# Two graph layers on one core: the first two row tiles' queries are formed in the first stage, and the last residual rows are loaded earlier

## The edit

Half of the projection weights `W` lies in a buffer that outlives stage one. When the last projection has used it, the queries of row tiles 0 and 1 are written there, at the end of the second convolution: TensorE forms them between turns 1 and 2 of the last block, after both parts of transposed block 0 are in. Stage two starts without its own first `q_pair`, `q_high` and `q_low`. The two last residual tiles get room of their own in `outT`, and their loads are issued together with those of the two before them, ahead of the loads of the second halves of the transposed blocks. The fourth tile of the last projection uses the PSUM bank of the first one again, so that the queries have a bank.

```diff
@@ convolutions: buffers and banks
-        W = sb("w_parts", [P, 2 * FT, 2, D], F32R)
+        W = [keep["Q"], sb("w_agg_parts", [P, FT, 2, D], F32R)]
...
-        tailP = [ps("tailP0"), ps("tailP1")]
-
-        tail_banks = [bank[:, 0:D] for bank in aggP + tailP]
+        tailP, firstQP = ps("tailP"), ps("first_qP")
+        qP = firstQP[:, :].rearrange("p (o n) -> p o n", o=FT)
+        q = W[0]
+
+        tail_banks = [bank[:, 0:D] for bank in (aggP[0], aggP[1], tailP, aggP[0])]
+        tail_xn = [xn[:, 0, :], xn[:, 1, :], outT[:, 0, 0:D], outT[:, 1, 0:D]]
@@ convolutions, sync
+            def last_x_load(k):
+
+                n = NT - TPB + k
+                if k < 2:
+                    sp.wait_ge(y_ready, n - 1)
+                load(tail_xn[k], x_rows, n).then_inc(rows_in[k % 2], 16)
+
             def xt_load(c, f):
...
-                sp.dma_start(XT[:, f, :, c * CH:(c + 1) * CH].bitcast(F32), x1T_dram[c, :, f, :, :]).then_inc(xt_in, 16)
+                sp.dma_start(XT[:, f, :, c * CH:(c + 1) * CH].bitcast(F32), x1T_dram[c, :, f, :, :])\
+                    .then_inc(xt_in if c else first_xt_in, 16)
...
                     if j == 14:
-                        x_load(e + 1, 0)
-                        x_load(e + 1, 1)
+                        for k in range(TPB):
+                            last_x_load(k)
             def finish(e):
                 for c in range(NB - 2):
                     xt_load(c, 1)
                 xt_load(NB - 2, 0)
                 xt_load(NB - 2, 1)
-                x_load(e, 2)
-                x_load(e, 3)
-                sp.wait_ge(xt_in, 16 * FT * (NB - 1))
+                sp.wait_ge(xt_in, 16 * FT * (NB - 2))
@@ convolutions, scalar (the same split in two for w2, and for both low parts on vector)
-                    copy(W[:, :, HI, :], w1_raw).then_inc(w_hi, 1)
+                    for i in range(2):
+                        copy(W[i][:, :, HI, :], w1_raw[:, FT * i:FT * i + FT, :]).then_inc(w_hi, 1)
@@ convolutions, scalar, finish
                 transposed_high(e, 0)
+                act.wait_ge(q_done, 1)
+                act.wait_ge(proj_done[2], NT)
+                copy(q[:, :, HI, :], qP).then_inc(q_hi, 1)
                 x1_store(2)
                 transposed_high(e, 1)
@@ convolutions, vector, finish
-                add_rows(e, 0, tail_banks[0])
+                add_rows(e, 0, tail_banks[0], tail_xn[0])
                 for k in range(1, TPB):
-                    add_rows(e, k, tail_banks[k])
+                    add_rows(e, k, tail_banks[k], tail_xn[k])
                     normalise(e, k - 1, tail_x1[k - 1] if k > 2 else None)
...
                 made_low(2, X, projP, e - 1, [1])
+                dve.wait_ge(q_hi, 1)
+                low(q[:, :, LO, :], qP, q[:, :, HI, :]).then_inc(q_lo, 1)
                 made_low(2, X, aggP, e)
@@ convolutions, tensor, finish
                 terms(2, of_agg).then_inc(proj_done[2], 1)
+                pe.wait_ge(y_ready, TPB * e + 1)
                 terms(3, of_src)
                 terms(3, of_agg).then_inc(proj_done[2], 1)
                 times_wa(e - 1)
-                for k in range(TPB):
-                    turn(e, k, tail_x1[k])
+                turn(e, 0, tail_x1[0])
+                turn(e, 1, tail_x1[1])
+                pe.wait_ge(first_xt_in, 16 * FT)
+                for o in range(FT):
+                    for f in range(FT):
+                        last = three(qP[:, o, :], lambda h: M[:, f, h, o * P:(o + 1) * P],
+                                     lambda h: XT[:, f, h, 0:2 * P], f == 0, f == FT - 1)
+                last.then_inc(q_done, 1)
+                turn(e, 2, tail_x1[2])
+                turn(e, 3, tail_x1[3])
                 times_wa(e, aggP)
@@ attention: q = keep["Q"]; the counts of q_done, q_hi and q_lo are one pair lower
-            q_high(0, 0)
-            q_high(0, 1)
             walk(act, step)
...
-            q_low(0, 0)
-            q_low(0, 1)
             mask_bias(0, 0, 0)
             walk(dve, step)
...
-                    if s == 0 or s == NC:
-                        pe.wait_ge(q_lo, 2 * k + u + 1)
+                    if (s == 0 or s == NC) and (not is_static(k) or k >= 1):
+                        pe.wait_ge(q_lo, 2 * k + u - 1)
...
-            q_pair(0)
             walk(pe, step)
@@ build
+            "Q": sb(ctx, "q", [P, FT, 2, 2 * P], F32R),
```

More of the change, by code:

```diff
@@ L125, in convolutions @@
         x1T_hi, x1T_lo, att_done = sem("x1T_hi"), sem("x1T_lo"), sem("att_done")
-        x1T_out, xt_in = sem("x1T_out"), sem("xt_in")
+        x1T_out, xt_in, first_xt_in = sem("x1T_out"), sem("xt_in"), sem("first_xt_in")
+        q_done, q_hi, q_lo = sem("first_q_done"), sem("first_q_hi"), sem("first_q_lo")
         def walk(eng, stream, epilogue1, epilogue2, finish):
@@ L231, in xt_load @@
                 sp.wait_ge(adj_used, 2 * STEPS * whole(2, NB - 1) + (2 * f + 1) * NB + c + 1)
-                sp.dma_start(XT[:, f, :, c * CH:(c + 1) * CH].bitcast(F32), x1T_dram[c, :, f, :, :]).then_inc(xt_in, 16)
+                sp.dma_start(XT[:, f, :, c * CH:(c + 1) * CH].bitcast(F32), x1T_dram[c, :, f, :, :])\
+                    .then_inc(xt_in if c else first_xt_in, 16)
             def epilogue2(e, j):
                 if is_static(e) and e == 0 and j == 2:
-                    sp.wait_ge(w_lo, 2)
+                    sp.wait_ge(w_lo, 4)
                     sp.wait_ge(outT_out[1], 16 * NB)
@@ L347, in epilogue1 @@
                     act.wait_ge(proj_done[1], 2 * NB)
-                    copy(W[:, :, HI, :], w2_raw).then_inc(w_hi, 1)
+                    for i in range(2):
+                        copy(W[i][:, :, HI, :], w2_raw[:, FT * i:FT * i + FT, :]).then_inc(w_hi, 1)
                 if j == 12:
@@ L438, in stream @@
                 if start and j == 12:
-                    dve.wait_ge(w_hi, 1)
-                    low(W[:, :, LO, :], w1_raw, W[:, :, HI, :]).then_inc(w_lo, 1)
+                    dve.wait_ge(w_hi, 2)
+                    for i in range(2):
+                        low(W[i][:, :, LO, :], w1_raw[:, FT * i:FT * i + FT, :], W[i][:, :, HI, :])\
+                            .then_inc(w_lo, 1)
                 if start and j == 3:
@@ L470, in epilogue1 @@
                 if is_static(e) and e == NB - 1 and j == 11:
-                    dve.wait_ge(w_hi, 2)
-                    low(W[:, :, LO, :], w2_raw, W[:, :, HI, :]).then_inc(w_lo, 1)
+                    dve.wait_ge(w_hi, 4)
+                    for i in range(2):
+                        low(W[i][:, :, LO, :], w2_raw[:, FT * i:FT * i + FT, :], W[i][:, :, HI, :])\
+                            .then_inc(w_lo, 1)
                 if j == 12:
@@ L487, in epilogue2, with add_rows @@
                     transposed_low(e, j - 13)
-            def add_rows(e, k, bank):
+            def add_rows(e, k, bank, residual=None):
                 n, s = TPB * e + k, k % 2
@@ L496, in add_rows @@
                 nc.vector.scalar_tensor_tensor(out=y[:, s, :], in0=bank, scalar=0.0,
-                                               in1=xn[:, s, :], op0=ALU.max, op1=ALU.add).then_inc(y_ready, 1)
+                                               in1=xn[:, s, :] if residual is None else residual,
+                                               op0=ALU.max, op1=ALU.add).then_inc(y_ready, 1)
                 dve.wait_ge(y_ready, n + 1)
@@ L610, in epilogue1 @@
                     else:
-                        pe.wait_ge(w_lo, 1)
+                        pe.wait_ge(w_lo, 2)
                         pe.wait_ge(m_lo, 1)
@@ L614, in epilogue1 @@
                         part = src if kt < FT else agg
-                        last = three(projP[o][:, :], lambda h: W[:, kt, h, o * P:(o + 1) * P],
+                        last = three(projP[o][:, :], lambda h: W[kt // FT][:, kt % FT, h, o * P:(o + 1) * P],
                                      lambda h: part[:, kt % FT, h, :], kt == 0, kt == 2 * FT - 1)
@@ L640, in epilogue2 @@
                         if not later(e):
-                            pe.wait_ge(w_lo, 2)
+                            pe.wait_ge(w_lo, 4)
                     if k >= 2:
@@ L656, in project @@
                     last = three(bank, lambda h: part[:, h, k * P:(k + 1) * P],
-                                 lambda h: W[:, kt, h, :], start and kt == kts[0], stop and kt == kts[-1])
+                                 lambda h: W[kt // FT][:, kt % FT, h, :], start and kt == kts[0], stop and kt == kts[-1])
                 return last
@@ L711, in attention @@
 def attention(nc, keep, adj_dram, x1_dram, z_dram, out):
-    H, XT, M, ident = keep["X"], x1T_view(keep), keep["M"], keep["ident"]
+    H, XT, M, ident, q = keep["X"], x1T_view(keep), keep["M"], keep["ident"], keep["Q"]
     SLOTS = 16
@@ L747, in attention @@
         flip_raw = sb("flip_raw", [P, CH], F32)
-        q = sb("q", [P, FT, 2, 2 * P], F32R)
         mx, sums = sb("mx", [P, 2, NC], F32), sb("sums", [P, 2, NC], F32)
@@ L974, in q_high @@
```

(7 more changed lines are left out.)

## The program it belongs to

```python
h = relu(concat([x, adj @ x], 1) @ W1)          # x: 4096x256, adj: 4096x4096
h = relu(concat([h, adj @ h], 1) @ W2)
x = layernorm(x + h)
S = adj + eye(4096)                             # second layer
h = x @ W
scores = where(S > 0, h @ U @ h.T, -inf)
att = softmax(scores) * (S > 0)
x = layernorm(x + (S * att) @ h)
```

## Baseline

| what | value |
|---|---|
| time, median of 3 runs | 1672.41 us (1672.4 to 1672.54) |
| the profiled execution's own time | 1673.26 us |
| its span in the trace | 1671.5 us |
| TensorE (PE) busy | 1640.1 us, 98% |
| VectorE (DVE) busy | 1028.5 us, 62% |
| ScalarE (ACT) busy | 731.6 us, 44% |
| GpSimd (POOL) busy | 543.4 us, 33% |
| mean granted TensorE clock | 0.996 |
| PE busy from 830 to 850 us | 13.03 of 20 us, granted clock 0.83 |
| DMA issue of one residual tile, one transposed block | 128 KB, 512 KB |

### Profiler output for the unedited kernel

How to read it: one execution, slowest core, us unless ns; L and a number is a source line. 1 busy time by engine, 2 the same in 40 slices (tenths; PEclk the granted TensorE clock), 3 DMA queues, 4 the chain that set the end, 5 groups by cost and what they waited for, 6 DMA issues and landing times. The chain is left out here.

```text
span 1671.5 us, 28129 instructions
## 1 busy us (share of the span) xinstructions
PE 1640.1 (98%) x8288; PEld 1374.9 (82%) x8288; DVE 1028.5 (62%) x2482; ACT 731.6 (44%) x1438; POOL 543.4 (33%) x479
## 2 busy tenths in 40 slices
PE   8999999999999999999979999999999999999997
PEld 6888888888888888888868888888888888888876
DVE  5555454555566666566556776666766666766665
ACT  5554444455444444444324344344444344444343
POOL 0000000000000000000026666666676666666663
PEclk9999999999999999999999999999999999999999
DMA  7665555565556665566845555555555555555551
GB/s 284 221 199 191 181 198 178 188 200 190 203 187 217 217 211 191 201 222 218 295 146 169 165 184 184 172 178 186 177 175 183 176 175 182 185 174 178 182 171 54
DMA packets 173199, 317.06 MB, mean 190 GB/s; under 512 B 19040, under 2 KB 98912, under 8 KB 172256
## 3 DMA queue, kind: packets, MB, share of 16 engines
q1 hardware_dynamic: 166384, 300.75, 55.5%
q10 hardware_dynamic: 6768, 15.73, 2.5%
HBM read 263.98 MB, written 52.43 MB: 189 GB/s over the span
## 5 line engine op out<-in xcount | busy, mean ns | idle before, releaser
L421 DVE TENSOR_TENSOR adj_parts<-adj_raw,adj_parts 128x512 fp32r<-128x512 f32 x512 | 349.9, 692 | 315.3 <-ACT adj_parts L287 314.6
L287 ACT ACTIVATE adj_parts<-adj_raw 128x512 fp32r<-128x512 f32 x512 | 320.7, 631 | 392.9 <-PE aggP L552 390.0
L922 POOL TENSOR_TENSOR pm<-pm,adj 128x512 f32<-128x512 f32 x252 | 334.9, 1347 | 66.6 <-ACT pm L1007 60.5
L275 POOL TENSOR_TENSOR rstd<-veps,neg_half 128x1 f32<-128x1 f32 x32 | 18.0, 562 | 822.8 <-DVE veps L504 822.8
L1103 DVE CUSTOM_DVE_ANT_0 pm<-scoreP,bias 128x512 f32<-128x512 f32 x256 | 176.4, 689 | 169.0 <-PE scoreP L1213 166.2
L997 ACT ACTIVATE turned<-turn_att 128x512 fp32r<-128x512 f32 x124 | 74.3, 599 | 378.1 <-PE turn_att L1253 378.1
L927 POOL TENSOR_TENSOR flip_parts<-flip_raw,flip_parts 128x512 fp32r<-128x512 f32 x124 | 161.9, 1306 | 204.5 <-ACT flip_parts L1013 201.4
L1007 ACT ACTIVATE pm<-pm,nmax 128x512 f32<-128x512 f32 x256 | 182.1, 715 | 85.8 <-DVE nmax L1112 85.8
L550 PE MATMUL aggP<-adj_parts,node_x 128*128 128x512 f32 x512 | 201.6, 394 | 7.8 <-DVE adj_parts L421 7.8
L1211 PE MATMUL scoreP<-node_h,q 128*128 128x512 f32 x512 | 202.6, 396 | 1.2 <-DVE q L1055 1.2
L550 PE MATMUL aggP<-adj_parts,node_h 128*128 128x512 f32 x512 | 202.2, 395 | 0.0
(11 more groups left out here) (163 smaller groups left out, 2650.5 us busy)
## 6 DMA issues: line engine op xcount, KB each, us to landing
adj_raw<-adjT SPq DMA_DIRECT2D x256, 512.0 KB, 3.4
adj<-adjN SPq DMA_DIRECT2D x128, 512.0 KB, 4.0
zd<-adj SPq DMA_DIRECT2D x124, 256.0 KB, 2.3
flip_raw<-zd SPq DMA_DIRECT2D x496, 64.0 KB, 2.0
x1T<-src_parts ACTq DMA_DIRECT2D x7, 1024.0 KB, 8.8
node_h<-x1T SPq DMA_DIRECT2D x14, 512.0 KB, 6.3
src_raw<-xT SPq DMA_DIRECT2D x8, 512.0 KB, 4.9
h1T<-outT ACTq DMA_DIRECT2D x8, 512.0 KB, 3.6
```

Source lines behind the costliest of these rows:

```text
L287: return nc.scalar.activation(out, value, ACT.Copy)
L421: return nc.vector.tensor_tensor(out, value, high.bitcast(F32), ALU.subtract)
L922: return nc.gpsimd.tensor_tensor(pm[:, slot(a), :], pm[:, slot(a), :], adj[:, a, :], ALU.mult)
```

## Expected

Between last aggregation and first score the prediction took a chain of small steps, not TensorE, as the limit. Its terms, 6.6 (residuals) + 2.86 (queries) - 0.3 (late mask) = 9.2 us, gave 1663.2 us, range 1661.4 to 1666.2.

## On the chip

New time over old: 0.9941, so faster.

The changed kernel took 1661.64 us (median of 4 runs, 1661.11 to 1663.18) against 1672.41 us before: 10.77 us less, ratio 0.9941 with a 95% interval of 0.9929 to 0.9953. The profiled execution took 1663.18 us, its span 1661.3 us; the profiled one before had a span of 1671.5 us, so the traces differ by 10.2 us.

A forecast was written before the change was run, and what follows sets the result against it.

The forecast's parts named there:

- a chain of small steps between the two stages: Between last aggregation and first score: small steps, not TensorE, set the time; shortening them was to give 9.2 us.
- The residual rows: End of stage one: with the rows there, tile 2's add comes at 832.6, the last split 6.6 us sooner.
- The query products in stage one: Between the turns of the last block: about 1.6 us of query products, costing the chain little there.
- The slow-clock stretch: End of stage one: part of the stretch at lower TensorE clock goes too; no separate size given.
- The way to no gain that was named: Stage one's end: queries' wait for the transposed block holds back turns 2 and 3, clock falls, 5 to 6 us more, about 1671.
- The queries at the start of attention: Stage two's start: first score follows by some 0.3 us instead of 3.2, 2.86 us gained.
- What attention gives back: Early attention: VectorE's first mask waits for the adjacency load and the first turn of weights may wait; 0.3 us taken off.

## Looking back

### Why the prediction held, and where its sum was off

The forecast was 1663.2 us, 9.2 us less than before, in a range from 1661.4 to 1666.2 us. The kernel took 1661.64 us, 10.77 us less, near the low end of the range. The main cause is the one forecast: a chain of small steps between the two stages was cut by 9.5 us in the trace, 6.65 us ahead of attention and 2.86 us at its start. Attention gave back more than forecast, and 2.1 us came from parts that the forecast had no term for (with 0.4 us lost to the same cause). With the terms that it had, as measured, it would have said 8.4 us (6.65 + 2.86 - 1.14), about 1664.0 us: still in the range. That the sum of 9.2 us came as near as it did is in part luck.

**The residual rows, forecast 6.6 us for the end of stage one.** Measured 6.65 us from the first tile's add to the last split, 19.23 us before and 12.58 us after. VectorE's add of the third tile was forecast at 832.6 us and started at 832.64. With the rows loaded ahead alone, and the queries left where they were, the kernel took 1664.25 us against a reference of 1671.38 us: 7.1 us less, also with the granted clock at 1.00 from 830 to 850 us. Of these, 5.73 us are the third tile's add, 3.24 us after the first one's instead of 8.97, and 1.3 us the steps behind it, which no longer run into the lower clock.

**The query products in stage one, forecast to cost the chain little.** With them this stretch is 12.58 us, without them 12.20: 0.38 us.

**The slow-clock stretch, forecast to go in part.** It went whole: from 830 to 850 us the granted clock was 0.83 before, when TensorE had stood idle 4.04 us, and 1.00 after. With the rows loaded ahead alone it was 1.00 too, so it takes no query products to hold the clock up. With only the queries moved TensorE still stood idle 3.14 us, its query products came 0.21 us apart and the last product behind them 0.12 us. There the queries stood in the slow stretch in place of the last product, which in the kernel before began at 0.21 us. Moving the queries alone gave 4.8 us where 1 to 2 us had been expected. Three things explain the excess: this, rows that landed 0.9 us sooner in that trace, and 1.46 us in the last interval of attention, which is the point on the added VectorE instruction below. The gains of the two parts overlap, and must not be added. The way to no gain that was named, query products that wait for the transposed block while the clock falls, did not come about: they began at 836.03 us, right behind the turns.

**The queries at the start of attention, forecast 2.86 us.** From the last split to the first score 3.88 us before, 1.02 us after: exactly 2.86.

**What attention gives back, forecast 0.3 us.** This is the step that failed, as a size: attention gave back 1.51 us up to the second row maximum. The reason was right: VectorE's first mask starts when the adjacency is there, 0.78 us after the first score before and 3.82 us after it in the changed kernel. The 0.3 us was set down without being worked out from these 3 us. VectorE made up 1.3 us of them, with 1.20 us for each mask and maximum instead of 1.36. The first row maximum came at 856.92 us, 13.92 us after the first score (12.19 before), TensorE stood idle 0.98 us before the first turn, and the first values came 18.95 us after the first score (17.81 before). With the first eight masks made without waiting for the adjacency that was 17.77 us, and the time from the first score to the second row maximum fell from 37.51 to 35.95 us; it was 36.00 before. So about 1.1 us of the loss is the late mask. The other 0.4 us is the point below.

**What the sum did not have.** The changed kernel has one VectorE instruction more than the kernel before (2483 against 2482, waits not counted). The same count came from a single idle memset, added to the kernel with the rows alone: the interval between the last two row maxima fell from 27.00 to 25.54 us (25.53 in the changed kernel), and the early part of attention grew by 0.40 us, with 0.36 us of idle time on VectorE that waits for nothing the profile shows. Moving the buffers by 4 KB or adding two ScalarE instructions left 27.0 us. All four profiled kernels with 2482 VectorE instructions have 27.0 us, all four with 2483 have 25.5. So one VectorE instruction decides where VectorE issues 0.36 to 0.38 us late; that it does so by moving the others in its code is an inference.

Before, that came late in the kernel: VectorE went on 1.21 us after TensorE's turn, against 0.83 us with the memset. The bias of the last chunk began at 1637.08, 0.04 us after a GpSimd split (1637.04 to 1638.30), and took 1.51 us instead of 0.42; VectorE's split behind it came late, and TensorE stood idle 2.02 us for it instead of 0.56. In the kernel with the memset it began 0.33 us ahead of that split and took 0.42 us. This brings about 1.1 us net (1.47 less 0.4), for a reason that has nothing to do with what was changed. The Trainium skill, in "SBUF — State Buffer", section "Who interferes with whom", says that a VectorE instruction in a two-port mode and a GpSimd instruction shut each other out whole, and that issue order decides who waits; the trace agrees, with 1.51 us behind a 1.26 us split and 0.42 us ahead of it. The Trainium skill says in "Runtime: NRT & Kernel Launch", section "Instruction fetch mechanics", that instructions are fetched in blocks and that a block's boundary is mostly hidden. No run here shows fetching itself; what was shown is only that one instruction more moves a 0.36 us gap.

The remaining 0.6 us came over 29 row tiles in between, 725.07 against 724.46 us. It came also, as 0.5 us, when the kernel with the rows alone got one memset, two ScalarE instructions or moved buffers, none of which touches the work of these row tiles; its cause is open. The trace's sum is then 6.65 + 2.86 - 1.51 + 1.47 + 0.61 = 10.1 us, and 10.2 with 0.08 us ahead of the stretch. The medians differ by 0.6 us more: the profiled execution of the changed kernel took 1.54 us more than its median, that of the kernel before 0.85 us more.

### What to carry to other kernels

At a seam between two stages, read which load is issued last and what stands behind it: two tiles of 128 KB at the end of a queue cost 7 us here. They were issued at 831.70 and landed 6.6 us later, VectorE waited for them until 838.45, and TensorE's granted clock fell while it stood idle for the row tile behind. Work moved from the start of a stage to the end of the one before is worth its whole length only as long as nothing else of the new stage arrives late; compare each helper's first start with the new start of the main engine (here 3.8 us later). And before you explain a gain or a loss of about 1 us that appears far from the edit, try what one idle instruction does.

### What the runs showed of the hardware

One idle 0.06 us memset at the start of attention changed the time from the first score to the second row maximum by +0.40 us and the last interval between row maxima by -1.46 us, some 760 us later (one profiled execution of each kernel). A VectorE bias instruction (f32 to bf16, 128x512) took 1.51 us when a GpSimd split of 1.26 us had started 0.04 us ahead of it, and 0.42 us when it was itself 0.33 us ahead. After 3.14 us of idle time TensorE's granted clock was at its lower level when the next products came: from 838 to 843 us the mean was 0.66, from 843 to 846 us 1.00, while TensorE had worked on from 839.11.
